# Building an edge table by accumulating indirect DMAs under the projections, in place of one-hot matmuls ahead of them

## The diff under test

The edge part ahead of the projections goes. Each key comparison now stands between units of wq, wk and wiq (two groups of three tiles after each unit from 1 to 17). There are three tables in HBM with three values per cell (weight, count, type code), and GpSimd adds the tiles into them in turn by 99 indirect DMAs in four batches, from unit 3 on; a DMA waits only for the one before it on the same table. The three tables are read into SBUF after the splits of wiv are done (they lie in the `raw` buffers and in that of the projections' low part); VectorE merges codes into the mask per row tile, GpSimd merges weights and counts. The load of wo waits for both merges. All 16 chunks of the FFN0 weight are quantised by VectorE, in 11 steps where there were 13, two steps after each split from unit 4, then four, and what is left in the middle of wo. The quantising of x has 11 steps too. The small loads are issued by SyncE behind wq, and x comes in three loads with statistics after each.

```diff
+TABS = 3
+PER = ET // TABS
+BATCHES = ((0, 4), (4, 12), (12, 22), (22, PER))
+BATCH_UNIT = (3, 7, 12, 18)
...
-    src_i = place("src_i", PA[2], [P, ET], I32)
-    dst_i = place("dst_i", PA[2] + 512, [P, ET], I32)
-    typ_i = place("typ_i", PA[2] + 1024, [P, ET], I32)
-    exp_i = place("exp_i", PA[2] + 1536, [P, ET], I32)
...
+    tabs = [place(f"tab{j}", RAW_AT + 4608 * j if j < 7 else PB[0] + 4608 * (j - 7), [P, N, 3], F32)
+            for j in range(NT * TABS)]
...
+            link(eng.tensor_scalar(near.bitcast(I32), src.bitcast(I32), 0x7FFFFFFF, None, ALU.bitwise_and))
+        elif i == 7:
+            link(eng.scalar_tensor_tensor(src, near, -BELOW, src, ALU.mult, ALU.add))
+        elif i == 8:
             link(eng.tensor_tensor(near, src, magic, ALU.add))
-        elif i == 7:
+        elif i == 9:
             link(eng.tensor_tensor(near, near, magic, ALU.subtract))
-        elif i == 8:
-            link(eng.tensor_tensor(src, near, src, ALU.subtract))
-        elif i == 9:
-            if fused:
-                link(eng.scalar_tensor_tensor(src, src, 16 * MAGIC, magic, ALU.mult, ALU.is_ge))
-            else:
-                link(eng.tensor_scalar(src, src, 16 * MAGIC, None, ALU.mult))
-                link(eng.tensor_tensor(src, src, magic, ALU.subtract))
-        elif i == 10:
-            if fused:
-                link(eng.scalar_tensor_tensor(src, src, -1.0 / (8 * MAGIC), magic, ALU.mult, ALU.mult))
-            else:
-                link(eng.tensor_scalar(src, src, 0.0, -1.0 / (8 * MAGIC), ALU.is_ge, ALU.mult))
-                link(eng.tensor_tensor(src, src, magic, ALU.mult))
-        elif i == 11:
-            link(eng.tensor_tensor(near, near, src, ALU.add))
...
-        if c in WHOLE:
-            return part + tuple(wq_own)
-        return part + (wq_t[SHARED.index(c) % 2], wq_t[2])
+        return (wf[:, c // 2, (c % 2) * HALF:(c % 2 + 1) * HALF], wf_scale[:, c * 16:(c + 1) * 16]) + tuple(wq_t)
+    def tiles_of(t, a, b):
+        return t[:, 0:ET].rearrange("p (r s) -> p r s", r=TABS)[:, :, a:b]
+    def table_tile(s, r):
...
+        return PER * r + s
...
+        for nt in range(NT):
+            sp.dma_start(x[:, nt, :], a["x"][nt * P:(nt + 1) * P, :]).then_inc(sem(f"x_tile{nt}"), 16)
+        square("wq", a["wq"])
+        sp.wait_ge(sem("zero_set"), 1)
+        for r in range(TABS):
+            sp.dma_start(edge_tab[r].rearrange("(p n) o -> p (n o)", p=P).rearrange("p (k n) -> p k n", k=3),
+                         zero_tab[:].unsqueeze(1).broadcast_to([P, 3, TABLE // P])).then_inc(sem("tab_zero"), 16)
...
+        for i in range(2):
+            load(PIECE["wk"] + i, a["wk"][i])
+        sp.dma_start(wf[:], a["wf"].rearrange("(t p) c -> p t c", p=P)).then_inc(wf_in, 16)
+        for i in range(2, SQ):
+            load(PIECE["wk"] + i, a["wk"][i])
+        for name in ("wiq", "wv", "wik", "wiv"):
             square(name, a[name])
-        sp.wait_ge(sem("mask_done"), 1)
-        sp.dma_start(wf[:], a["wf"].rearrange("(t p) c -> p t c", p=P)).then_inc(wf_in, 16)
-        for name in ("wiq", "wv", "wik", "wiv", "wo"):
-            square(name, a[name])
+        sp.wait_ge(lo_done, unit_of("wiv") + 8)
+        sp.wait_ge(unit_used, unit_of("wv") + 8)
+        for r in range(TABS):
+            sp.wait_ge(sem(f"edge_added{r}"), 16 * PER)
+        for nt in range(NT):
+            for r in range(TABS):
+                sp.dma_start(tabs[TABS * nt + r][:],
+                             edge_tab[r][nt * P * N:(nt + 1) * P * N, :].rearrange("(p n) o -> p n o", p=P)) \
+                    .then_inc(sem(f"tab_in{nt}"), 16)
+        sp.wait_ge(sem("w_merged"), NT)
+        sp.wait_ge(sem("codes_merged"), NT)
+        square("wo", a["wo"])
...
-        for i, c in enumerate(SHARED):
-            pool.wait_ge(sem("wq_front"), i + 1)
-            for step in range(QFRONT, QSTEPS):
-                quant_step(pool, link, step, *weight_chunk(c), fused=False)
-            pool.engine_nop().then_inc(sem("wq_done"), 1)
-        pool.wait_ge(sem("tab_zero"), 16)
-        pool.wait_ge(sem("cells_ready"), 2)
-        for t in range(ET):
-            pool.indirect_dma_start(edge_tab, bass.IndirectOffsetOnAxis(ap=cell[:, t:t + 1].bitcast(U32), axis=0),
-                                    ew_sum[:, t:t + 1], None, bounds_check=TABLE - 1, compute_op=ALU.add) \
-                .then_inc(sem("edge_added"), 16)
-            pool.wait_ge(sem("edge_added"), 16 * (t + 1))
+        pool.wait_ge(sem("tab_zero"), 16 * TABS)
+        for b, (first, end) in enumerate(BATCHES):
+            pool.wait_ge(sem("cells_ready"), b + 1)
+            for i in range(first, end):
+                for r in range(TABS):
+                    t = table_tile(i, r)
+                    if i:
+                        pool.wait_ge(sem(f"edge_added{r}"), 16 * i)
+                    pool.indirect_dma_start(edge_tab[r],
+                                            bass.IndirectOffsetOnAxis(ap=cell[:, t:t + 1].bitcast(U32), axis=0),
+                                            vals[:, t, :], None, bounds_check=TABLE - 1, compute_op=ALU.add) \
+                        .then_inc(sem(f"edge_added{r}"), 16)
+        for nt in range(NT):
+            t = tabs[TABS * nt:TABS * nt + TABS]
+            pool.wait_ge(sem(f"tab_in{nt}"), 16 * TABS)
+            pool.tensor_tensor(w_out[nt][:], t[0][:, :, 0], t[1][:, :, 0], ALU.add)
+            link(pool.tensor_tensor(counts[:, nt, :], t[0][:, :, 1], t[1][:, :, 1], ALU.add))
+            pool.tensor_tensor(w_out[nt][:], w_out[nt][:], t[2][:, :, 0], ALU.add)
+            link(pool.tensor_tensor(counts[:, nt, :], counts[:, nt, :], t[2][:, :, 1], ALU.add))
+            pool.engine_nop().then_inc(sem("w_merged"), 1)
...
+        def compare_group(s):
+            dve.wait_ge(sem("edge_keys"), s + 1)
+            for r in range(TABS):
+                t = table_tile(s, r)
+                ins = dve.scalar_tensor_tensor(same_key[:, s % 3, r, :], bank[4 + s % 2][:, r * P:(r + 1) * P],
+                                               key_f[:, t:t + 1], before[:], ALU.is_equal, ALU.mult,
+                                               accum_out=dead[:, t:t + 1])
+            ins.then_inc(sem("key_cmp"), 1)
+        def edge_batch(b):
+            first, end = BATCHES[b]
+            part = lambda t: tiles_of(t, first, end)
+            sums = bank[6 + b % 2][:, 0:4 * ET].rearrange("p (r s c) -> p r s c", r=TABS, c=4)[:, :, first:end, :]
+            out = vals[:].rearrange("p (r s) c -> p r s c", r=TABS)[:, :, first:end, :]
+            dve.wait_ge(sem("key_cmp"), end)
+            dve.scalar_tensor_tensor(out[:, :, :, 2], part(dead), 0.0, part(ti1).bitcast(F32), ALU.is_equal, ALU.mult)
+            link(dve.tensor_scalar(part(alive), part(dead), 0.0, None, ALU.is_equal))
+            link(dve.scalar_tensor_tensor(part(alive), part(key_f), spare[:], part(alive), ALU.subtract, ALU.mult))
+            dve.tensor_scalar(part(cell), part(alive), spare[:], None, ALU.add)
+            dve.wait_ge(sem("edge_sums"), b + 1)
+            dve.tensor_scalar(out[:, :, :, 1], sums[:, :, :, 3], 1.0, None, ALU.add)
+            link(dve.tensor_reduce(part(ew_tmp), sums[:, :, :, 0:3], AX.X, ALU.add))
+            dve.tensor_tensor(out[:, :, :, 0], part(ew_tmp), part(edge_w), ALU.add).then_inc(sem("cells_ready"), 1)
+        def key_unit(u):
+            if u % 4 == 3:
+                name, hi, lo, bias = (("wq", pair_hi[1], pair_lo[1], "bq"), ("wk", pair_hi[2], pair_lo[2], "bk"),
+                                      ("wiq", None, None, None))[u // 8]
+                if hi is not None:
+                    t_half(name, u % 8 // 4, hi, lo, bias_cols[bias])
+            for s in (2 * u - 2, 2 * u - 1):
+                if 0 <= s < PER:
+                    compare_group(s)
+            if u in BATCH_UNIT:
+                edge_batch(BATCH_UNIT.index(u))
+            lo_upto(u + 5)
...
+        def mask_rows(nt):
+            t0, t1, t2 = [tabs[TABS * nt + r][:, :, 2] for r in range(TABS)]
+            dve.wait_ge(sem(f"tab_in{nt}"), 16 * TABS)
+            link(dve.copy_predicated(t0, t1.bitcast(I32), t1))
+            link(dve.copy_predicated(t0, t2.bitcast(I32), t2))
+            dve.tensor_scalar(bit_0[:], t0.bitcast(I32), 1 << 23, None, ALU.bitwise_and)
+            link(dve.tensor_scalar(bit_1[:], t0.bitcast(I32), 1 << 24, None, ALU.bitwise_and))
+            dve.copy_predicated(sel_a[nt][:], bit_0[:], type_sp[:, 1:2].broadcast_to([P, N]))
+            link(dve.copy_predicated(sel_b[nt][:], bit_0[:], type_sp[:, 3:4].broadcast_to([P, N])))
+            link(dve.copy_predicated(sel_a[nt][:], bit_1[:], sel_b[nt][:]))
+            link(dve.copy_predicated(att_mask[:, nt, :], t0.bitcast(I32), sel_a[nt][:]))
+            dve.engine_nop().then_inc(sem("codes_merged"), 1)
...
+        mask_rows(0)
         chunk_scores(0)
+        mask_rows(1)
         for c in range(CHUNKS):
             if c + 1 < CHUNKS:
```

(176 more changed lines are left out.)

297 lines of the change are left out of this document (91 added, 206 removed).

## The computation

```python
# edges: src, dst, type; the last edge that names a cell decides its mask
mask = full((N, N), -inf).at[src, dst].set(softplus(type_weights)[edge_type - 1])
mask[diagonal] = where(isneginf(diag), w[3], diag)
q, k, v = x @ wq.T + bq, x @ wk.T + bk, x @ wv.T + bv
q2, k2, v2 = q @ wiq.T + biq, k @ wik.T + bik, v @ wiv.T + biv     # 16 heads of 64
attn = softmax(q2 k2^T / 8 + mask); x = x + (attn v2) @ wo.T + bo
# FFN0: x and weight in blocks of 32, scaled by max/7.5 and rounded to an fp6 grid
x = x + dequant(quant(layernorm(x))) @ dequant(quant(weight)).T + bias
# later layers use how many edges each cell has, and the summed edge_weight of each cell
```

## The kernel as it stood

| what | value |
|---|---|
| median of three runs | 2244.76 us |
| the profiled execution's own time, and its span | 2248.17 us, 2246.4 us |
| busy share of the span | TensorE 90%, VectorE 71%, ScalarE 46%, GpSimd 19% |
| first matmul on x | 20.12 us |
| projections, attention, wo | about 194 to 401, 401 to 500, 500 to 536 us |
| std of the first layer norm: ready after ScalarE has issued 22 small loads | 18.71 us |
| one compare of keys on VectorE (128x128), x99 | 348 ns, one every 0.27 us |
| the two key matmuls of a tile, x99 each | 288 and 281 ns, one every 0.11 us |
| the split into the low part (128x1024) on VectorE, 30 to 95 us / 160 to 750 us | 1218 / 1493 ns |
| one 128x384 matmul of a projection at full clock | one every 0.175 us |
| the 99 indirect DMAs on GpSimd | 1971 ns each, 482 to 1011 us, median 3.1 us to landing |
| copy with a predicate, 128x384 (VectorE) | 584 ns |
| a pass over 128x1024 in the quantising of x | 1225 ns, or 694 ns for a tensor with constants |

### Its profile

One profiled execution on the slowest core, in us unless ns is written; L12 is line 12 of the kernel. 1 busy time (PEld: TensorE's weight loads), 2 busy tenths in 40 slices (PEclk: granted clock), 3 DMA queues, 4 the chain that ended last, 5 costly groups with the idle time before them and its releaser, 6 DMA issues.

```text
span 2246.4 us, 27942 instructions
## 1 busy us (share of the span) xinstructions
PE 2020.8 (90%) x9185; PEld 1442.4 (64%) x9185; DVE 1592.2 (71%) x2483; ACT 1040.7 (46%) x1596; POOL 418.4 (19%) x251
## 2 busy tenths in 40 slices
PE   3999999677887999999999999998978787999998
PEld 2557999335453677777777777776657554545553
DVE  5787798976755789898898989898353666353342
ACT  2001333443022587787778787876243222243231
POOL 0000599964434323240000000000000000000000
PEclk7699999898988999999999999998989897999999
DMA  5001433112121599998889888987213133999997
GB/s 178 0 0 72 155 133 129 38 38 38 25 67 0 192 340 329 337 330 324 335 308 360 306 336 333 338 334 290 75 46 115 38 131 112 363 376 399 375 359 306
DMA packets 97836, 469.67 MB, mean 209 GB/s; under 512 B 25984, under 2 KB 28544, under 8 KB 53472
## 3 DMA queue, kind: packets, MB, share of 16 engines
q1 hardware_dynamic: 78632, 467.07, 55.1%
q0 software_dynamic: 14256, 0.06, 1.6%
q10 hardware_dynamic: 4872, 1.55, 0.4%
HBM read 466.42 MB, written 2.21 MB: 209 GB/s over the span
## 4 chain that ended last, share of the span: by engine, by line
PE 77%; DVE 12%; DMA 4%; issue 3%; ACT 3%; ACTq 1%; DVEq 0%; SPq 0%
PE bank L347 17%; PE bank L348 16%; PE bank L349 16%; PE bank L2151 7%; DMA raw<-in_w_up 3%; PE bank L1802 2%; PE bank L1803 2%; PE bank L1908 2%; DVE w_lo L342 2%; PE bank L1953 2%; PE bank L353 1%; PE bank L354 1%; PE bank L1700 1%; DVE w_lo L492 1%; PE bank L2072 1%
## 5 line engine op out<-in xcount | busy, mean ns | idle before, releaser
L342 DVE TENSOR_TENSOR w_lo<-raw,w_hi 128x1024 fp32r<-128x1024 f32 x616 | 742.9, 1248 | 204.0 <-ACT w_hi L337 193.1
L337 ACT ACTIVATE w_hi<-raw 128x1024 fp32r<-128x1024 f32 x612 | 630.6, 1056 | 542.8 <-PE bank L349 531.9
L641 POOL DMA_INDIRECT edge_tab<-ew_sum,cell x99 | 195.2, 1971 | 335.7 <-DMA edge_tab<-ew_sum,cell 334.7
L347 PE MATMUL bank<-w_hi,hid_hi 128*120 128x512 f32 x512 | 209.8, 410 | 4.1 <-DVE w_lo L342 2.7
L347 PE MATMUL bank<-w_hi,xe_hi 128*120 128x512 f32 x512 | 203.1, 397 | 1.5 <-DVE xe_lo L1449 1.5
L348 PE MATMUL bank<-w_lo,hid_hi 128*120 128x512 f32 x512 | 202.0, 394 | 0.0
L349 PE MATMUL bank<-w_hi,hid_lo 128*120 128x512 f32 x512 | 201.6, 394 | 0.0
L349 PE MATMUL bank<-w_hi,xe_lo 128*120 128x512 f32 x512 | 201.5, 393 | 0.0
L348 PE MATMUL bank<-w_lo,xe_hi 128*120 128x512 f32 x512 | 201.3, 393 | 0.0
L492 DVE TENSOR_TENSOR w_lo<-raw,w_hi 128x1024 fp32r<-128x1024 f32 (+1 forms) x92 | 98.6, 1096 | 129.3 <-ACT w_hi L487 129.2
L2151 PE MATMUL bank<-raw,act_sb 128*64 128x512 f32 (+1 forms) x704 | 164.3, 621 | 11.5 <-DVE x_res L1471 11.5
(11 more groups left out here) (383 smaller groups left out, 3648.1 us busy)
## 6 DMA issues: line engine op xcount, KB each, us to landing
raw<-in_c_fc SPq DMA_DIRECT2D x128, 1024.0 KB, 5.0
raw<-in_c_proj SPq DMA_DIRECT2D x128, 1024.0 KB, 5.7
raw<-in_w_down SPq DMA_DIRECT2D x80, 1024.0 KB, 9.0
raw<-in_w_up SPq DMA_DIRECT2D x40, 1024.0 KB, 10.9
raw<-in_w SPq DMA_DIRECT2D x10, 1024.0 KB, 6.0
raw<-in_wq SPq DMA_DIRECT2D x4, 1024.0 KB, 8.0
raw<-in_wk SPq DMA_DIRECT2D x4, 1024.0 KB, 4.9
wf<-in_wf SPq DMA_DIRECT2D x1, 4096.0 KB, 14.8
```

Source lines behind the costliest of these rows:

```text
L337: act.activation(w_hi[u % SPL][:], raw[n % RAW][:, u % 2, :], ACT.Copy).then_inc(hi_done, 1)
L342: dve.tensor_tensor(w_lo[u % SPL][:, 0:w], raw[(u // 2) % RAW][:, u % 2, 0:w], w_hi[u % SPL][:, 0:w].bitcast(F32), ALU.subtract).then_inc( ...
L347: pe.matmul(o, lh, rh, start=start, stop=False)
L641: pool.indirect_dma_start(edge_tab, bass.IndirectOffsetOnAxis(ap=cell[:, t:t + 1].bitcast(U32), axis=0), ew_sum[:, t:t + 1], None, bounds_ ...
```

## Timing with the edit

Run time went down by 4.8%.

The kernel after the change takes 2134.2 us (median of four runs, 2132.49 to 2139.16) against 2243.78 us before (2242.56 to 2245.05): ratio 0.9515, 95% interval 0.9498 to 0.9532. The profiled executions span 2137.2 us and 2246.4 us, 109.2 us apart; the one after was the slowest of its four (2139.16 us).

The account below looks back on a forecast made before the run. The prediction took a serial order to bound the kernel where the change acts: -126 - 10 + 3 - 3 = -136 us, less 4 us of gain for a cold clock, giving 2112 us, range 2085 to 2160.

Parts of the forecast that it names:

- the start of the table's chain: Table built in HBM, during the projections: indirect DMAs were to begin from unit 3, at 48 us.
- the mask merges: Merging table codes into the mask on VectorE: three merges of about 4.5 us each were to come into attention.
- attention: Attention stage: undisturbed VectorE scaling and quantising steps leaving, against three added mask merges, about 10 us less.
- wo: Stage after attention: the last 30 quantising steps were to roughly fit beside TensorE, costing plus 3 us.
- The main cause: Ahead of the projections: a serial order binds; the change removes 165 us from the path, the table being the new rival.
- the way named in which the time could end on the other side: Table's indirect DMAs: three chains do not overlap, 99 at 3.85 us last to 430 us, about 2280 us; slower 0.05.
- The pace of the chain: Table's indirect DMAs on GpSimd: 99 times about 2.1 us, ending near 255 us, the rest hidden by three tables.
- Reading and merging the first rows: Between the table's end and attention: reading the first row tile (1.8 MB) and merging it adds about 15 us.
- The projections: Projections with key comparisons inside 17 units: some 25 us more, starting at about 22 us and ending near 250 us.
- Quantising x: Quantising of x, after wo and ahead of FFN0's matmuls: was to save 3 us.
- start of attention: From the start of the kernel to attention: attention starts near 275 us instead of 401, a gain of 126 us.
- a cold clock at the start: Start of the kernel: 4 us taken off the forecast gain for a cold clock.

## Review

### Why the prediction was right, and where its terms were off

The forecast was 2112 us with a range of 2085 to 2160; measured were 2134.2 us, in the range, 22 us above the likeliest case. The direction and its cause held; four of its terms were too good: the start of the table's chain, the mask merges, attention and wo.

**The main cause held.** The forecast said that the kernel is bound by a serial order where the change acts, that the 165 us of edge work ahead of the projections leave the path, and that the table built in HBM becomes the new bound. The first projection matmul now starts at 20.7 us instead of 194 us, and the first mask is applied to scores at 289.9 us instead of 406.8 us. That is 116.9 us, more than the whole difference of the spans (109.2 us); what follows takes 7 us of it back. From 60.9 us on the chain of indirect DMAs runs with hardly a gap (GpSimd waited 7.9 us in all for earlier ones), lands at 269.5 us, and the read of the tables ends at 276.8 us, 11 us after VectorE took the last projection (266.0 us). With each of the 99 DMAs made to wait for the one before, the kernel took 2329.28 us (one run): one every 4.10 us instead of 2.1, attention 196 us later. This was also the way named in which the time could end on the other side (about 2280 us, at 3.85 us a DMA); it stays away because with three tables GpSimd waits 0.30 us and not 2.3 us before an issue.

**The pace of the chain held, its start did not.** The forecast was 99 DMAs at 2.1 us from 48 us on, and attention near 275 us. The pace was 2.1 us (208.7 us for all 99). Reading and merging the first rows, forecast at about 15 us, took 20.4 us (269.5 to 289.9). Attention so began 14.9 us later than forecast, but the gain fell short by 9.1 us only: the forecast counted from 401 us in the kernel before, where the first mask was applied at 406.8 us. Above all, the first DMA was issued at 60.9 us, 12.9 us late. The trace shows why: SyncE issues the 17 small loads behind 5.3 MB of zeroes, one such issue takes up to 6.4 us (0.49 us for the same load when it goes ahead of the zeroes), the last is issued at 40.5 us, and ScalarE, which waits for them before it splits further weights, stands for 19.5 us; VectorE (14.4 us) and TensorE (9.5 us) stand behind it.

SyncE and ScalarE of the kernel after, start of the span (start us, us, instruction, idle before it):

```profile
4.33 6.74 SPq L516 DMA_DIRECT2D edge_tab<-zero_tab  x3
11.11 6.37 SPq L520 DMA_DIRECT2D bc_bq<-in_bq  x1
...
29.23 9.30 SPq L520 DMA_DIRECT2D gate<-in_gate  x3
...
40.48 0.46 SPq L520 DMA_DIRECT2D up_last<-in_b_up_last  x1
...
42.32 2.95 ACT L332 ACTIVATE w_hi<-raw 128x1024 fp32r<-128x1024 f32 x3 [19.47 <-DMA up_last<-in_b_up_last]
```

With the small loads issued first and that wait moved behind the splits (both at once), the chain started at 49.2 us and the kernel took 2128.25 us, 6 us less. The step that failed is the start of the chain after four undisturbed units (a unit is half a load of 1 MB of weight): the order of SyncE's loads was taken to be free of cost.

**The projections ended late too, unseen.** They were forecast to end near 250 us (the forecast's own terms, 22 + 207 + 25, give 254), and VectorE took the last one at 266.0 us, or at 259.3 us in the kernel without that stall. TensorE's granted clock was 0.95 there and not 0.99 as before. What is left without the stall has no run of its own. None of it shows in the time, because the table came later still: in that part the forecast was lucky.

**Attention was to lose 10 us and lost none** (93.9 us before, 93.5 us after). The gain behind the forecast is real: with the quantising moved to VectorE alone in the kernel before, attention took 73 us and the kernel 26 us less. VectorE's scaling, slowed beside GpSimd's passes, fell from 34.4 to 20.9 us, and VectorE's own quantising steps in attention (9.6 us) were gone. The change uses up these 21 us. The forecast set three mask merges of 4.5 us against them (the first of which it had already counted ahead of attention) and nothing for splits. The second and the third merge lie inside attention and take 8.3 and 6.1 us, and TensorE waits 8.1 and 5.0 us behind them. The first four splits of wo, which before were done ahead of attention, cannot be (wo is loaded only when the tables have left its buffers) and stand in the middle of it, 3.9 us of ScalarE and 4.6 us of VectorE; TensorE waits 5.6 us behind them. The three waits make 18.7 us; with the quantising half alone no such wait was longer than 1.9 us.

TensorE of the kernel after, its three long waits in attention:

```profile
300.77 1.54 PE L1866 MATMUL bank<-ident,att_s 128*128 128x128 f32 x6 [8.13 <-DVE att_s L1214]
308.94 1.54 PE L1866 MATMUL bank<-ident,att_s 128*128 128x128 f32 x6 [5.04 <-DVE att_s L1214]
...
356.44 1.54 PE L1866 MATMUL bank<-ident,att_s 128*128 128x128 f32 x6 [5.56 <-DVE att_s L1214]
```

The granted clock was 0.85 in this attention and 0.96 in the one of 73 us, and the six matmuls behind each wait take 1.54 us where they take 1.07 us elsewhere. No run was made that moves the splits, or the clock, alone.

ScalarE and VectorE of the kernel after, in the middle of attention:

```profile
341.70 3.88 ACT L332 ACTIVATE w_hi<-raw 128x1024 fp32r<-128x1024 f32 x4
```

```profile
349.82 4.62 DVE L337 TENSOR_TENSOR w_lo<-raw,w_hi 128x1024 fp32r<-128x1024 f32 x4
```

**A mask merge was priced at 4.5 us.** The three took 13.1, 8.3 and 6.1 us. Two errors: the copies within the tables take 1.43 us each and not 0.58 us even when undisturbed, and the first merges run beside GpSimd's merges. With GpSimd's merges held back until VectorE's were done, each took 6.1 us and the kernel 2124.67 us, 9.5 us less. Of these 9.5 us the first merge can explain 7.0 us; attention got no shorter (94.5 us), as GpSimd's merges then ran beside VectorE's scaling. The Trainium skill says on its page "SBUF — State Buffer", in "Who interferes with whom", that VectorE and GpSimd share one pair of ports, and that a VectorE instruction with two inputs in SBUF contends with a GpSimd instruction that reads SBUF. The trace agrees with a conflict (copies of 0.58 to 0.67 us took 1.32 to 1.75 us beside GpSimd, and the splits into the low part, 1218 ns alone, took 1493 ns on average in the stretch of the kernel before that has GpSimd's passes); the page does not name the predicated copy.

**wo was to lose 3 us and lost 11.** The forecast had the last 30 quantising steps fit beside TensorE. They stand ahead of the evacuation of wo's second half, when TensorE has only a few us of work left: it stopped at 417 us and waited 19.1 us (8.1 before). With the 14 of them that follow the last split left out (8.4 us of VectorE), the wait was 10.7 us and the kernel took 2123.42 us, 10.8 us less, of which the stretch from attention's end on shows 8.4 us. The other 16, between the splits, were still done in that run; what is left of wo's loss (47.3 us against 44.7) was not traced further.

**Quantising x** was to save 3 us and saved 3.4 us.

The sum, forecast against measured: start of attention -126 and -116.9 us, attention -10 and -0.4, wo +3 and +11.0, quantising x -3 and -3.4: -136 and -109.7 us. The forecast also held back 4 us for a cold clock at the start; no run shows that term by itself.

### What to carry to other kernels

When accumulating DMAs must be ordered for correctness, split the target into as many tables as hide the round trip (here 2.3 us behind two further issues of 1.85 us) and merge at the end; the pace is then the issuing engine's. Look for what the new order puts in front of small loads and in the buffers of the next stage: here small loads queued behind 5 MB of zeroes delayed the chain by 12.9 us, and a weight that could not be loaded while its buffers held the tables put its splits into attention. An engine that works off the critical path can still cost time through the other one's instructions: moving GpSimd's passes to VectorE brought 26 us, and holding its merges back until VectorE's were done brought 9.5 us.

### What the runs showed that was not expected

- A DMA issue on SyncE took 6.37 us with 5.3 MB of writes queued ahead of it, where the same small load took 0.49 us in the kernel with the small loads first. Zeroes are not needed for it: there, with wq and x queued ahead, later small loads still took up to 2.98 us, and all 17 took from 4.5 to 24.5 us (11.1 to 40.9 us behind the zeroes).
- Two indirect DMAs that go to different tables can follow each other at 1.86 us with the data of the first still on its way (3.5 us to landing in the median, up to 28.6 us), and with the heavy loads beside them (DMA share 0.54 in the projections) the pace was 2.1 us a DMA, while under a DMA share of 0.91 chained ones of the kernel before were 7.7 us apart on average (13 in 100 us).
- Predicated copies between columns of the tables that lie 12 bytes apart take 1.43 us for 128x384, against 0.58 us between packed tiles.
